# Vision tower on one core: third feed-forward's first transposes by pairs of tiles, smallest row sum inverted, raw projections' first transposes ahead of the last output tiles

## The chip, the cores and the metric

The kernel runs as one program on one core of a Trainium2 chip. The metric is the device time of an execution in microseconds. TensorE (PE) multiplies and transposes, VectorE (DVE), ScalarE (ACT) and GpSimd (POOL) do elementwise work, SyncE (SP) issues DMAs. The engines run their own instruction queues in order and meet at semaphores.

## What is computed

Sixteen images of 3x128x128 become 1024 tokens of width 192. A token block (patch embedding, layer norm, position table, feed-forward, windowed softmax attention, feed-forward) is followed by a quantized attention and a third feed-forward with masked weights, each behind a layer norm and with a residual sum:

```python
h = _L0_tok_ref(x, ...)
h = h + _L0_attn_ref(_layernorm(h, axis=-1), L0_attn_w_in, L0_attn_w_out)
h = h + _L0_ffn_ref(_layernorm(h, axis=-1), L0_ffn_w_fc, ...)

# _L0_attn_ref; every fake_quant takes one scale from the largest magnitude of its whole input
qkv = jnp.einsum('bsd,ed->bse', x, wq_in)
q, k, v = jnp.split(qkv, 3, axis=-1)
...
scores = fake_quant(jnp.einsum('bhqd,bhkd->bhqk', q, k) / jnp.sqrt(Dh))
attn = fake_quant(jax.nn.softmax(scores, -1))
ctx = fake_quant(...)
r = fake_quant(jnp.einsum('bsd,ed->bse', ctx, wq_out)) + fake_quant(x)
rn = (r - mean) / jnp.sqrt(var + BN_EPS)
return fake_quant(rn)

# _L0_ffn_ref
h = new_gelu(jnp.einsum('bte,he->bth', x, w_fc * C0) + b_fc * c0b)
out = jnp.einsum('bth,eh->bte', h, w_proj * C1) + b_proj * c1b
```

## The kernel before

The 1024 tokens are eight tiles of 128, used as four pairs ("duos", index `u`) and as two halves (`h`) of four tiles. Features are 192 wide and go to PE as 128 + 64 rows; a value of 32 bits is split into a high and a low half of 16 bits (`hl`, index `z`), so a hidden tile of a feed-forward takes five products of 512 columns (`hidden`) and an output tile three products for each of six hidden tiles (`out_tokens`, 36 for a pair of tiles).

The order of the work is written out by hand. `task_list()` names every group that PE writes into one of the eight PSUM banks; group number n uses bank n mod 8. PE's `begin` asserts that its program follows this list and waits until the engine that reads the group eight places earlier is through (`drained`); `end` counts `task_done` up. A reader waits with `full` until `task_done` has passed its group's number, so a group is seen as done only when all groups ahead of it in the list are done. Each engine's own program is straight-line code: what is written first waits first.

`hold_clock(n)` writes n products of 512 columns into a bank that nobody reads ("fillers"): they only keep PE occupied.

*Raw projections* (end of the second feed-forward, begin of the quantized attention). PE makes the output tiles `ff2b` of duos 0 to 3. DVE adds them to the residual (`second_add`, L1252), takes statistics (L890, L893), POOL makes the reciprocal deviation (L454, L455), DVE normalises (`norm`, L899) into `xn` (printed xr), ACT takes the high half of `xn` (L586) and DVE the low half (L931, semaphore `xs3_ready`, printed vd). With both duos of a half ready, PE transposes the half (`stack`, groups `aT`, L1558 and L1562: 16 transposes into two banks); for half 0 ACT copies both banks to `xt` (L739, L754), for half 1 ACT one and DVE the other (L1311). Then PE makes raw q and k of the half (`raw_qk`, L1904) and raw v (L1586); ACT copies them out (L745, L749) and DVE takes maxima (L1274). DVE's program has, after the low halves of duos 0 and 1: the sums and statistics of duos 2 and 3, then `norm(2)`, a maximum, the low half of 2, `norm(3)`, a maximum, the low half of 3, two maxima of half 0, and the copy L1311. ACT's has: the two copies of half 0, the high half of 2, two q copies, the high half of 3, two k copies.

*Row sums*. ACT makes the exponentials of 12 heads in the order `SOFTMAX_HEADS` (L794, `s_exp`). For the heads whose number in that order is in `FOLDED`, POOL adds the two halves of each row block (L506) and DVE sums the 32 folded values for each of 8 blocks (L1383); for the others DVE sums 64 values straight. DVE inverts the sums (L1388), takes the largest inverse over heads and blocks (L1401), PE transposes that column across partitions (`spread("prob")`, L1576), DVE reduces it (L884) and scales.

*Third feed-forward*. The groups `back` give the quantized result, DVE adds it to the residual (`third_sum`, L1467), and the same chain of statistics, norm, high and low halves follows, duos 0 and 1 first. PE transposes half 0 (`cT`, two banks): ACT copies three quarters of the data from the first bank (L849), DVE the rest from the second (L1477). Then come the hidden tiles 0 to 3 of half 0, the transposes of half 1, hidden tiles 4 and 5, and half 1's hidden tiles between the output tiles `ff2c`. ACT takes the GELU of every hidden tile (L574, order fixed), the high halves of hidden tiles 1, 3 and 5 (L564, after GELU 2, 4 and 5), and `between` says after which GELU it copies half 1's stack.

Of the kernel before, what the change touches and what calls it, by code (L numbers as in the profile page):

```python
# [21 lines left out]
ALU = mybir.AluOpType  # L22
ACT = mybir.ActivationFunctionType
AX = mybir.AxisListType
# [13 lines left out]
HALF = T // HALVES  # L38
# [23 lines left out]
def task_list():  # L62
# [4 lines left out]
    def stack(s, h):  # L67
        return [(s, h, c) for c in range(2)]
# [41 lines left out]
    def raw(kind, h):  # L110
        return [(kind, h, c) for c in range(CHUNKS)]

    t += [("ff2b", 2), ("ff2b", 3)] + raw("aT", 0) + raw("aq", 0) + raw("ak", 0)
# [9 lines left out]
    t += stack("cT", 0) + first[:4] + stack("cT", 1) + first[4:]  # L123
# [24 lines left out]
FOLDED = [0, 1, 2, 3, 4, 5, 6, 7, 8, 10]  # L148
# [3 lines left out]
def build_tower(nc, x, patch_w, consts, mix, rows, cols, ff1_w, ff2_w, qkv_w, proj_w,  # L152
                w_in, w_out, w_fc, w_proj, out):
    with ExitStack() as ctx:
# [190 lines left out]
        def full(eng, *name):  # L345

            eng.wait_ge(task_done, TASK[name] + 1)
            return banks[TASK[name] % BANKS]
# [5 lines left out]
        def over(ap, n):  # L354

            return ap.unsqueeze(1).to_broadcast([ap.shape[0], n, ap.shape[1]])

        def half(h):
            return slice(h * HALF, (h + 1) * HALF)
# [171 lines left out]
        def _(act):  # L531
# [315 lines left out]
            def third_stack(h):  # L847
                bank = full(act, "cT", h, 0)
                act.activation(xt[:, 1:3, half(h)], bank[:, :].bitcast(F16).rearrange("p (z t) -> p z t", z=2),  # L849
                               ACT.Copy).then_inc(s["xt_ready"], 1)  # L850

            third_stack(0)
            for u in (2, 3):
                third_input(u)
            for h in range(HALVES):
                gelu("ff1c", h, b0_col, pm[:, 6:7], pm[:, 5:6],
                     between=lambda m: third_stack(1) if (h, m) == (0, 2) else None)

        @block.vector
        def _(dve):  # L860
# [13 lines left out]
            def need(n):  # L874
                dve.wait_ge(s["dve_step"], n)
# [523 lines left out]
            need(inverses(8, HEADS, row_sums(10, HEADS)))  # L1399

            dve.tensor_reduce(amc[:, 7:8], rinv[:], AX.XY, ALU.max).then_inc(s["amax_part"], 1)  # L1401
            gathered("prob")
            link(dve.tensor_scalar(sca[:, 18:19], amg[:, 7:8], TINY, 1.0 / QMAX, ALU.max, ALU.mult))
# [71 lines left out]
            def third_stack(h):  # L1475
                bank = full(dve, "cT", h, 1)
                dve.tensor_copy(xt[:, 0, half(h)], bank[:, 0:HALF // 2].bitcast(F16)).then_inc(s["xtb_ready"], 1)  # L1477

            for h in range(HALVES):
                if h == 0:  # L1480
                    for u in (0, 1):
                        third_sum(u)
                        third_stats(u)
                else:
                    third_sum(2)
                    third_sum(3)
                    third_stack(0)
                    third_stats(2)
                    third_stats(3)
                for u in (2 * h, 2 * h + 1):  # L1490
                    norm(u, 2 * DUOS, "xn3_ready")
                for u in (2 * h, 2 * h + 1):
                    low_input(u, DUOS)
# [11 lines left out]
            split_hidden(pm[:, 5:6], lambda m: third_stack(1) if m == 1 else None)  # L1505
# [5 lines left out]
        def _(pe):  # L1511
# [37 lines left out]
            def stack(stage, h, xs, ready=lambda u: None):  # L1549
# [15 lines left out]
                end(last[1])  # L1565

# [345 lines left out]

            out_tokens("ff2b", 3, ff2_hl, 2 * FM)
            normalised_stack(0)
            hold_clock(3)
# [116 lines left out]
            hold_clock(15)  # L2032

            pe.wait_ge(s["fcw_ready"], 2)
            pe.wait_ge(s["xs3_ready"], 6)
            stack("cT", 0, xs_b)
# [3 lines left out]
            hidden("ff1c", 0, fc_hl, range(0, 4))  # L2040
            pe.wait_ge(s["xs3_ready"], 8)
            stack("cT", 1, xs_b)
            hidden("ff1c", 0, fc_hl, range(4, FM))
# [86 lines left out]
```

## Time and profile before

| | |
|---|---|
| three runs | 238.06, 238.91 (median), 239.70 us |
| profiled execution | 237.7 us, span 235.9 us, mean granted clock 0.964 |
| PE | 207.4 us busy (88%), 1962 products |
| DVE | 193.3 us busy (82%), 437 instructions |
| ACT | 143.9 us busy (61%), 228 |
| POOL | 56.0 us busy (24%), 90 |

A busy share is an average over stages; it counts PE's fillers as busy. Whether an engine holds up the end is read from who waits for it in each stage. Times inside the trace are microseconds from the start of the span.

### The profile page before, as it was taken

Reading aid. Unit: us, or ns where it says so; the run is one execution under the profiler, and the core shown is the slowest. Engines: PE = TensorE matmul, PEld = TensorE weight load, DVE = VectorE, ACT = ScalarE, POOL = GpSimd, SP = SyncE. Lnnn points to the kernel's source line nnn. Section 1 sums busy time; section 2 is a strip of 40 time slices with the busy share of each in tenths; the row PEclk is TensorE's granted clock in tenths of the full one; section 3 lists DMA queues with packets and bytes.
Section 4 is the critical chain, followed back from the end, with each engine's and each line's share of the span. In section 5 each row is a group of like instructions: output and inputs, shape, how many; then the busy total and the mean of one; then the engine's idle time right before and its main releaser. Section 6 shows DMA issues by size and latency. Waiting matters only on the chain.

```text
span 235.9 us, 4964 instructions
## 1 busy us (share of the span) xinstructions
PE 207.4 (88%) x1962; PEld 132.7 (56%) x1962; DVE 193.3 (82%) x437; ACT 143.9 (61%) x228; POOL 56.0 (24%) x90
## 2 busy tenths in 40 slices
PE   8898999999999999999999977987779406999995
PEld 4897444536646889754887545432345103344785
DVE  0499899989698795879788888989898796888952
ACT  4116699346339877669443787979784394259630
POOL 7012300060110033030112305347360101330700
PEclk9999999999999999999999999799999955899999
DMA  6999402000000000000000000000000000000013
GB/s 208 381 410 266 159 0 68 35 0 4 0 3 0 3 4 3 0 0 3 0 3 0 1 3 1 4 0 3 0 0 3 0 0 3 1 0 0 3 33 103
DMA packets 4811, 10.07 MB, mean 43 GB/s; under 512 B 857, under 2 KB 2457, under 8 KB 4788
## 3 DMA queue, kind: packets, MB, share of 16 engines
q1 hardware_dynamic: 4644, 9.74, 12.3%
q8 instruction: 16, 0.26, 0.5%
q14 instruction: 7, 0.06, 0.1%
q10 hardware_dynamic: 144, 0.01, 0.0%
HBM read 8.96 MB, written 0.79 MB: 41 GB/s over the span
## 4 chain that ended last, share of the span: by engine, by line
PE 53%; DVE 27%; ACT 11%; issue 4%; DMA 2%; POOL 1%; SPq 1%; DVEq 0%; POOLq 0%; ACTq 0%
PE bank L1608 10%; PE bank L1597 9%; PE bank L1540 6%; DVE hh L967 3%; PE bank L1586 3%; PE bank L1904 2%; DVE hh L1409 2%; PE bank L1664 2%; PE bank L1637 2%; DMA x_sb<-in_x 2%; PE bank L1701 2%; PE bank L1558 2%; PE bank L1723 2%; ACT x_sb L794 2%; PE bank L1576 1%
## 5 line engine op out<-in xcount | busy, mean ns | idle before, releaser
L1597 PE MATMUL bank<-xt,ff_hl 128*128 128x512 f16 x120 | 27.3, 379 | 0.2 <-ACT xt L555 0.2
L1540 PE MATMUL bank<-ff_hl,eye 128*128 128x512 f16 (+1 forms) x95 | 26.2, 402 | 0.0
L574 ACT ACTIVATE pt<-bank,cols_sb,pw 128x512 f32<-128x512 f32 x24 | 17.9, 772 | 11.0 <-PE bank L1597 11.0
L1597 PEld LDWEIGHTS bank<-xt,ff_hl 128*128 128x128 f16 x120 | 11.5, 98 | 13.2 <-ACT xt L555 0.7
L1664 PE MATMUL bank<-wp_sb,x_sb 128*128 128x192 f32 x96 | 16.5, 329 | 0.8 <-DMA x_sb<-in_x 0.8
L967 DVE SCALAR_TENSOR_TENSOR hh<-pt,pw,hh 128x512 f16<-128x512 f32 x24 | 17.0, 746 | 0.2
L1576 PE MATMUL bank<-const_sb,amc 128*128 128x128 f32 x19 | 4.8, 304 | 14.0 <-DVE amc L1455 9.0
L1664 PEld LDWEIGHTS bank<-wp_sb,x_sb 128*128 128x128 f32 x96 | 15.7, 191 | 1.6 <-DMA wp_sb<-in_patch_w 1.1
L1540 PEld LDWEIGHTS bank<-ff_hl,eye 128*128 128x128 f16 x95 | 9.6, 106 | 9.8 <-issue 3.6
L454 POOL TENSOR_SCALAR var_eps<-mv 128x2 f32<-128x2 f32 x12 | 2.9, 238 | 50.2 <-DVE mv L893 50.2
L1597 PE MATMUL bank<-xt,fc_hl 128*128 128x512 f16 x60 | 13.6, 379 | 0.3 <-ACT xt L849 0.3
L967 DVE SCALAR_TENSOR_TENSOR hh<-pt,pm,hh 128x512 f16<-128x512 f32 x12 | 10.0, 860 | 3.6 <-ACT hh L564 3.4
L1608 PE MATMUL bank<-ff_hl,hh 128*128 128x192 f16 x144 | 12.5, 246 | 0.0
L1608 PE MATMUL bank<-pj_hl,hh 128*128 128x192 f16 x144 | 12.5, 246 | 0.0
L1608 PEld LDWEIGHTS bank<-ff_hl,hh 128*128 128x128 f16 x144 | 11.9, 98 | 0.9 <-DVE hh L967 0.2
L1608 PEld LDWEIGHTS bank<-pj_hl,hh 128*128 128x128 f16 x144 | 11.9, 98 | 0.9 <-DVE hh L967 0.2
L1576 PEld LDWEIGHTS bank<-const_sb,amc 128*128 128x128 f32 x19 | 2.3, 137 | 17.8 <-DVE amc L1455 9.2
L574 ACT ACTIVATE pt<-bank,b_col,pm 128x512 f32<-128x512 f32 x12 | 8.8, 774 | 4.9 <-PE bank L1597 4.9
L628 ACT ACTIVATE x_sb<-x_sb 128x512 f32<-128x512 f32 x12 | 7.0, 632 | 7.2 <-DVE x_sb L1094 7.1
L474 POOL TENSOR_TENSOR x_sb<-x_sb,rmax 128x512 f32<-128x512 f32 x4 | 4.2, 1042 | 29.8 <-DVE rmax L1102 29.8
L564 ACT ACTIVATE hh<-pt,pw 128x512 f16<-128x512 f32 x14 | 9.7, 720 | 0.1
L1597 PEld LDWEIGHTS bank<-xt,fc_hl 128*128 128x128 f16 x60 | 5.7, 98 | 7.1 <-ACT xt L849 0.8
(284 smaller groups left out, 517.7 us busy)
## 6 DMA issues: line engine op xcount, KB each, us to landing
x_sb<-in_x SPq DMA_DIRECT2D x7, 384.0 KB, 7.7
wide_in<-in_ff_w SPq DMA_DIRECT2D x1, 768.0 KB, 7.3
wide_in<-in_w_fc SPq DMA_DIRECT2D x1, 768.0 KB, 4.2
wp_sb<-in_patch_w SPq DMA_DIRECT2D x2, 288.0 KB, 3.7
wide_out<-in_ff_w SPq DMA_DIRECT2D x1, 576.0 KB, 9.7
win_sb<-in_w_in SPq DMA_DIRECT2D x1, 576.0 KB, 11.8
wide_out<-in_w_proj SPq DMA_DIRECT2D x1, 576.0 KB, 3.7
out<-xr SPq DMA_DIRECT2D x3, 192.0 KB, 2.2
```

The source lines that it names most:

```text
L564: act.activation(hh[:, 0, n % FM, half(h)], g32[:, n % PAIRS, :], ACT.Identity, scale=up).then_inc(s["hhi_ready"], 1)
L574: act.activation(g32[:, n % PAIRS, :], bank[:, :], ACT.Gelu_apprx_tanh, bias=bias[:, m:m + 1], scale=scale).then_inc(s["g_ready"], 1)
L628: act.activation(v, v, ACT.Exp).then_inc(s["exp_ready"], 1)
L794: act.activation(S[:, i, :], bank[:, :], ACT.Exp, scale=sca[:, 16:17]).then_inc(s["s_exp"], 1)
L967: dve.scalar_tensor_tensor(out=hh[:, 1, m, half(h)], in0=g32[:, n % PAIRS, :], scalar=up, in1=hh[:, 0, m, half(h)], op0=ALU.mult, op1=ALU. ...
L1409: dve.tensor_tensor(s16[:, i, :].rearrange("p (a k) -> p a k", k=WIN), S[:, i, :].rearrange("p (a k) -> p a k", k=WIN), bc(rinv[:, SOFTMAX ...
L1540: pe.matmul(banks[(at[0] + ahead) % BANKS][:, 0:columns], eye16[:], w2, start=True, stop=True)
L1576: ins = pe.transpose(bank[:, 128 * (j - a):128 * (j - a) + 128], amc[:, j:j + 1].to_broadcast([128, 128]), eye)
L1586: ins = pe.matmul(bank[:, D * i:D * i + D], lhs(2 * u + i, c), w(c), start=c == 0, stop=c == chunks - 1)
L1597: ins = pe.matmul(bank[:, :], w[:, z, c, 128 * m:128 * m + 128], xt[:, k, half(h)], start=n == 0, stop=n == len(products) - 1)
L1608: ins = pe.matmul(area, hh[:, a, m, 128 * t:128 * t + 128], w[:, b, m, :], start=start and m == ms[0] and n == 0, stop=stop and m == ms[-1 ...
L1664: ins = pe.matmul(bank[:, D * (t % 2):D * (t % 2) + D], x_sb[:, t, 128 * k:128 * k + 128], wp_sb[:, k, :], start=k == 0, stop=k == KP - 1)
```

## The change

There are three parts. In the raw projections PE's transposes of half 0 stand ahead of the output tiles of duo 3, and three fillers are dropped. In the row sums head number 11 is folded by POOL too, the smallest sum is found and inverted alone for the reduction, and the inverses of the last four heads are made after the signal to PE. In the third feed-forward half 0 is transposed by duos, each into a bank of its own with all three parts of its 256 tokens (`quarter_stack`); ACT copies the first, DVE the second, the latter ahead of `third_sum(3)`; hidden tile 4 comes ahead of the transposes of half 1, ACT copies half 1's stack after GELU 3 instead of GELU 2, and there are 14 fillers instead of 15.

```diff
-    t += [("ff2b", 2), ("ff2b", 3)] + raw("aT", 0) + raw("aq", 0) + raw("ak", 0)
+    t += [("ff2b", 2)] + raw("aT", 0) + [("ff2b", 3)] + raw("aq", 0) + raw("ak", 0)
...
-    t += stack("cT", 0) + first[:4] + stack("cT", 1) + first[4:]
+    t += stack("cT", 0) + first[:5] + stack("cT", 1) + first[5:]
...
-FOLDED = [0, 1, 2, 3, 4, 5, 6, 7, 8, 10]
+FOLDED = [0, 1, 2, 3, 4, 5, 6, 7, 8, 10, 11]
...
+        def quarter(h, r):
+            return slice(h * HALF + r * HALF // 2, h * HALF + (r + 1) * HALF // 2)
+
+        def turned_quarter(bank):
+
+            return bank[:, 0:3 * HALF // 4].bitcast(F16).rearrange("p (k t) -> p k t", k=3)
...
# ACT
-            third_stack(0)
+            bank = full(act, "cT", 0, 0)
+            act.activation(xt[:, :, quarter(0, 0)], turned_quarter(bank), ACT.Copy).then_inc(s["xt_ready"], 1)
...
-                     between=lambda m: third_stack(1) if (h, m) == (0, 2) else None)
+                     between=lambda m: third_stack() if (h, m) == (0, 3) else None)
...
# DVE
-            need(inverses(8, HEADS, row_sums(10, HEADS)))
-
-            dve.tensor_reduce(amc[:, 7:8], rinv[:], AX.XY, ALU.max).then_inc(s["amax_part"], 1)
+            need(row_sums(10, HEADS))
+            need(mark(dve.tensor_reduce(amc[:, 63:64], rsum[:], AX.XY, ALU.min)))
+            dve.reciprocal(amc[:, 7:8], amc[:, 63:64]).then_inc(s["amax_part"], 1)
+            rest = mark(dve.reciprocal(rinv[:, 8:HEADS, :], rsum[:, 8:HEADS, :]))
             gathered("prob")
+            need(rest)
...
+            def third_quarter():
+                bank = full(dve, "cT", 0, 1)
+                dve.tensor_copy(xt[:, :, quarter(0, 1)], turned_quarter(bank)).then_inc(s["xtb_ready"], 1)
...
                     third_sum(2)
+                    third_quarter()
                     third_sum(3)
-                    third_stack(0)
...
# PE
+            def quarter_stack(stage, r, xs):
+
+                bank = turned_quarter(begin(stage, 0, r))
+                for z in range(2):
+                    for i in range(2):
+                        pe.transpose(bank[:, 1 + z, 128 * i:128 * i + 128], xs[:, 2 * r + i, z, LOW:D], eye16[:])
+                for i in range(2):
+                    for z in range(2):
+                        ins = pe.transpose(bank[LOW * z:LOW * z + LOW, 0, 128 * i:128 * i + 128], xs[:, 2 * r + i, z, 0:LOW],
+                                           eye16[:])
+                end(ins)
...
+            normalised_stack(0)
             out_tokens("ff2b", 3, ff2_hl, 2 * FM)
-            normalised_stack(0)
-            hold_clock(3)
             pe.wait_ge(s["wq_ready"], 1)
...
-            hold_clock(15)
+            hold_clock(14)
 
             pe.wait_ge(s["fcw_ready"], 2)
-            pe.wait_ge(s["xs3_ready"], 6)
-            stack("cT", 0, xs_b)
+            for r in range(2):
+                pe.wait_ge(s["xs3_ready"], r + 5)
+                quarter_stack("cT", r, xs_b)
...
-            hidden("ff1c", 0, fc_hl, range(0, 4))
-            pe.wait_ge(s["xs3_ready"], 8)
-            stack("cT", 1, xs_b)
-            hidden("ff1c", 0, fc_hl, range(4, FM))
+            hidden("ff1c", 0, fc_hl, range(0, 5))
+            stack("cT", 1, xs_b, lambda u: pe.wait_ge(s["xs3_ready"], u + 7))
+            hidden("ff1c", 0, fc_hl, range(5, FM))
```

PE at the raw projections, before (L1608 are output tiles, L1558 and L1562 transposes, L1540 fillers, L1904 raw q and k):

```order
L1608 MATMUL bank<-ff_hl,hh 128x192 x72
L1558 MATMUL bank<-eye,vd 128x128 x4
L1562 MATMUL bank<-eye,vd 64x128 x4
L1558 MATMUL bank<-eye,vd 128x128 x4
L1562 MATMUL bank<-eye,vd 64x128 x4
L1540 MATMUL bank<-ff_hl,eye 128x512 x3
L1904 MATMUL bank<-xt,win_q 96x512 x12
```

and in the changed kernel (L1634 are output tiles, L1572 and L1576 transposes, L1930 raw q and k):

```order
L1634 MATMUL bank<-ff_hl,hh 128x192 x36
L1572 MATMUL bank<-eye,vd 128x128 x4
L1576 MATMUL bank<-eye,vd 64x128 x4
L1572 MATMUL bank<-eye,vd 128x128 x4
L1576 MATMUL bank<-eye,vd 64x128 x4
L1634 MATMUL bank<-ff_hl,hh 128x192 x36
L1930 MATMUL bank<-xt,win_q 96x512 x12
```

The second 36 output products moved behind the 16 transposes, and the fillers are gone. DVE's rows at this place are the same in both.

ACT at the third feed-forward, before (L586 high half of the input, L849 copies of a stack, L574 GELU, L564 high half of a hidden tile):

```order
L586 ACTIVATE vd<-xr 128x2x192 x2
L849 ACTIVATE xt<-bank 128x2x512
L586 ACTIVATE vd<-xr 128x2x192 x2
L574 ACTIVATE pt<-bank,b_col,pm 128x512 x3
L849 ACTIVATE xt<-bank 128x2x512
L564 ACTIVATE hh<-pt,pm 128x512
L574 ACTIVATE pt<-bank,b_col,pm 128x512 x2
```

and in the changed kernel (L593, L860 and L856 for the two copies, L581, L571):

```order
L593 ACTIVATE vd<-xr 128x2x192 x2
L860 ACTIVATE xt<-bank 128x3x256
L593 ACTIVATE vd<-xr 128x2x192 x2
L581 ACTIVATE pt<-bank,b_col,pm 128x512 x3
L571 ACTIVATE hh<-pt,pm 128x512
L581 ACTIVATE pt<-bank,b_col,pm 128x512
L856 ACTIVATE xt<-bank 128x2x512
```

The copy of half 1's stack moved behind a high half and a fourth GELU, and the first copy has 768 columns instead of 1024.

## Rows read from the trace of the kernel before

**Rows 1.** The page: granted clock in 40 slices, and the last chain's shares.

```profile
PEclk9999999999999999999999999799999955899999
...
PE 53%; DVE 27%; ACT 11%; issue 4%; DMA 2%; POOL 1%; SPq 1%; DVEq 0%; POOLq 0%; ACTq 0%
```

**Rows 2.** Timeline, PE, raw projections: start us, us, engine line op out<-in xcount [idle<-releaser].

```profile
121.22 6.28 PE L1608 MATMUL bank<-ff_hl,hh 128*128 128x192 f16 x72
...
127.33 0.39 PE L1558 MATMUL bank<-eye,vd 128*128 128x128 f16 x4
...
130.09 2.76 PE L1904 MATMUL bank<-xt,win_q 128*96 128x512 f16 x12 [0.82 <-ACT xt L754]
...
135.87 2.76 PE L1904 MATMUL bank<-xt,win_q 128*96 128x512 f16 x12
```

**Rows 3.** Timeline, DVE, raw projections.

```profile
124.30 1.24 DVE L931 TENSOR_TENSOR vd<-xr,vd 128x384 f16<-128x384 f32 x2
...
127.54 0.62 DVE L1252 SCALAR_TENSOR_TENSOR x<-bank,pw,x1p 128x384 f32<-128x384 f32 x1 [0.54 <-PE bank L1608]
...
130.75 0.67 DVE L899 TENSOR_SCALAR xr<-x,mv,rstd 128x192 f32<-128x192 f32 x2
...
132.63 0.56 DVE L931 TENSOR_TENSOR vd<-xr,vd 128x384 f16<-128x384 f32 x1 [0.62 <-ACT vd L586]
...
135.36 0.41 DVE L1311 COPY xt<-bank 128x512 f16<-128x512 f16 x1
```

**Rows 4.** Timeline, ACT, raw projections.

```profile
130.94 1.24 ACT L745 ACTIVATE yt<-bank 96x512 f32<-96x512 f32 x2 [0.70 <-PE bank L1904]
...
132.08 0.51 ACT L586 ACTIVATE vd<-xr 128x384 f16<-128x384 f32 x1
```

**Rows 5.** Timeline, POOL, DVE and PE, end of the row sums.

```profile
163.94 3.62 POOL L506 TENSOR_TENSOR pt<-x_sb 128x256 f32<-128x256 f32 x5 [0.76 <-ACT x_sb L794]
...
169.29 0.25 DVE L1401 TENSOR_REDUCE amc<-rinv 128x1 f32<-128x96 f32 x1
...
169.59 0.13 PEld L1576 LDWEIGHTS bank<-const_sb,amc 128*128 128x128 f32 x1 [1.82 <-DVE amc L1401]
...
169.96 0.29 DVE L884 TENSOR_REDUCE amg<-bank 128x1 f32<-128x128 f32 x1 [0.42 <-PE bank L1576]
```

**Rows 6.** Groups by form, DVE: busy us, mean ns of one | idle before, releaser.

```profile
L1383 DVE TENSOR_REDUCE rsum<-pt 128x8 f32<-128x256 f32 x10 | 3.6, 410 | 0.2 <-POOL pt L506 0.2
...
L1404 DVE RECIPROCAL sca<-sca 128x1 f32<-128x1 f32 x1 | 0.2, 164 | 0.0
...
L1477 DVE COPY xt<-bank 128x512 f16<-128x512 f16 x2 | 0.8, 422 | 0.3 <-PE bank L1562 0.3
```

**Rows 7.** Timeline, all engines, third feed-forward.

```profile
203.63 1.23 DVE L931 TENSOR_TENSOR vd<-xr,vd 128x384 f16<-128x384 f32 x2
...
204.97 0.38 PE L1558 MATMUL bank<-eye,vd 128*128 128x128 f16 x4 [0.39 <-issue]
...
206.53 0.61 DVE L890 BATCH_NORM_STATS2 stats<-x 128x6 f32<-128x192 f32 x2
...
207.03 4.49 PE L1597 MATMUL bank<-xt,fc_hl 128*128 128x512 f16 x20 [0.35 <-ACT xt L849]
...
210.68 2.10 ACT L574 ACTIVATE pt<-bank,b_col,pm 128x512 f32<-128x512 f32 x3
...
212.55 5.57 PE L1597 MATMUL bank<-xt,fc_hl 128*128 128x512 f16 x25
...
212.66 1.02 ACT L849 ACTIVATE xt<-bank 128x1024 f16<-128x1024 f16 x1
...
214.18 1.45 ACT L574 ACTIVATE pt<-bank,b_col,pm 128x512 f32<-128x512 f32 x2
```

**Rows 8.** Timeline, PE and DVE, the 23 fillers before the scores' reduction.

```profile
148.95 6.41 PE L1540 MATMUL bank<-ff_hl,eye 128*128 128x512 f16 x23
...
153.86 0.16 DVE L1354 TENSOR_REDUCE amc<-amc 128x1 f32<-128x7 f32 x1
```

More of the change, by code:

```diff
@@ L845, in _, with third_stack @@
                 third_input(u)
-            def third_stack(h):
-                bank = full(act, "cT", h, 0)
-                act.activation(xt[:, 1:3, half(h)], bank[:, :].bitcast(F16).rearrange("p (z t) -> p z t", z=2),
+            def third_stack():
+                bank = full(act, "cT", 1, 0)
+                act.activation(xt[:, 1:3, half(1)], bank[:, :].bitcast(F16).rearrange("p (z t) -> p z t", z=2),
                                ACT.Copy).then_inc(s["xt_ready"], 1)
-            third_stack(0)
+            bank = full(act, "cT", 0, 0)
+            act.activation(xt[:, :, quarter(0, 0)], turned_quarter(bank), ACT.Copy).then_inc(s["xt_ready"], 1)
             for u in (2, 3):
@@ L1473, in third_stats, with third_stack @@
                 stats_of(x3, u)
-            def third_stack(h):
-                bank = full(dve, "cT", h, 1)
-                dve.tensor_copy(xt[:, 0, half(h)], bank[:, 0:HALF // 2].bitcast(F16)).then_inc(s["xtb_ready"], 1)
+            def third_quarter():
+                bank = full(dve, "cT", 0, 1)
+                dve.tensor_copy(xt[:, :, quarter(0, 1)], turned_quarter(bank)).then_inc(s["xtb_ready"], 1)
+            def third_stack():
+                bank = full(dve, "cT", 1, 1)
+                dve.tensor_copy(xt[:, 0, half(1)], bank[:, 0:HALF // 2].bitcast(F16)).then_inc(s["xtb_ready"], 1)
             for h in range(HALVES):
@@ L1503, in output @@
                                          op1=ALU.add).then_inc(s["out_ready"], 1)
-            split_hidden(pm[:, 5:6], lambda m: third_stack(1) if m == 1 else None)
+            split_hidden(pm[:, 5:6], lambda m: third_stack() if m == 1 else None)
             split_hidden(pm[:, 5:6], lambda m: output(0) if m == 3 else None)
```

## The prediction

> **What bounds the kernel now.** I read the page first, then the chain that ended last, then timelines of the three places that the change touches, and the windows view for the clock. Four fifths of the last chain are PE and DVE work [rows 1]: no engine is the bound alone, they hand the path to and fro, so each place has to be read for who is waited for. The time here is that of the profiled execution, 237.7 us with a span of 235.9; the median of the runs shown is 238.91, 1.2 above it.
>
> At the first place (raw projections) PE runs two groups of output products back to back from 121.22, the transposes at 127.33, three fillers, and then waits 0.82 us for ACT's copy before the raw q and k products of half 0 at 130.09; those of half 1 start at 135.87 [rows 2]. The reader should look at what releases that second start: DVE's copy L1311 ends at 135.77, 0.10 earlier [rows 3]. DVE's queue up to it is nearly unbroken from 127.54, where it took the last output tiles (L1252, released by PE), with one wait of 0.62 us for ACT in it. DVE is therefore the path here; PE's holes are filled with fillers that nobody needs.
>
> At the second place DVE ends its row sums, inverts them, takes the largest inverse (169.29, 0.25 us) and PE starts the transposition at 169.59 [rows 5]. Nothing runs beside it that could be late instead: DVE is the path.
>
> At the third place the first transposes start at 204.97, the first hidden products at 207.03 after ACT's copy, and the second half's products can start 10 products after 212.55 [rows 7]. From 207.03 PE has no hole up to the end of the chain, so whatever holds PE there is paid in full.
>
> **The change, part by part. Raw projections.** The first L1608 group of 36 takes half of 121.22 to 127.33, about 3.0, and ends near 124.4 (a 0.2 us hole for its last hidden tile lies in that). The transposes now come next and wait for DVE's second low half, which ends at 124.30 + 1.24 = 125.54 [rows 3]. So PE waits 1.15 us, transposes from 125.6 to 126.7 (1.1, the gap between the end of the twenty products and 212.55 in [rows 7], the same 16 transposes), and the last output tiles run 126.7 to 129.7. PE itself comes out ahead: the raw products start at 129.7 rather than 130.09, 0.4 earlier, and ACT's two copies are hidden behind the output tiles.
>
> But the waiting transposes have the output tiles queued behind them, and DVE's L1252 needs these tiles: it cannot start at 127.54, it starts at about 129.7 + 0.15 = 129.87, 2.33 us later. DVE's order is not changed, so both remaining normalisations stand behind it. The second of them (L899, 130.75 to 131.42) moves to 133.08 to 133.75. ACT's input copy after it stood at 132.08 because ACT was then busy with its q copies (from 130.94, after 0.70 us of waiting for PE [rows 4]); it had 0.66 us in hand after DVE, and starts now at 133.79. DVE's low half L931 thus moves from 132.63 to 134.35, by 1.7 and not 2.33: the wait of 0.62 [rows 3] absorbs the rest. Behind it come two maxima and the copy L1311, with no wait among them, then the half-1 products: 135.87 becomes 137.6. Cost: **+1.7 us**. Ends: +2.3 if nothing is absorbed, +1.4 if ACT's copy also starts earlier than I have it. The dropped three fillers are worth nothing on this path. PE stands idle meanwhile, about 1.15 us at 124.4 and 2 us before the half-1 transposes.
>
> **Smallest row sum.** POOL adds one fold: its five in a row take 3.62 from 163.94, 0.72 each, so the eleventh ends at 167.56 + 0.72 = 168.28 [rows 5]. DVE sums it in 0.41, takes the minimum in 0.25 (the row at 169.29, same size) and inverts one column in 0.16 [rows 6]; with 0.04 between dependent instructions (DVE to PE it is 0.05, 169.54 to 169.59): 168.32, 168.73, 169.02, 169.22, and PE at 169.27 against 169.59. Gain: **-0.3 us**. The inverses of the last heads now run while PE transposes, in the 0.42 us in which DVE waited before 169.96; a second such inversion of 32 values fits to within a few hundredths, and would cost about 0.1 if it didn't. Ends: -0.5 and -0.1.
>
> **Third feed-forward.** One filler fewer frees PE 0.2 us earlier, at 204.37; the first pair of tiles is there at 203.63 + 0.62 = 204.25, so the first quarter runs from 204.42 and the second ends at 205.6. ACT copies the first, DVE the second. The DVE copy has 768 columns where the row has 512 in 0.42 [rows 6]: the ends are 0.42 and twice that, 0.84; I take 0.63, in proportion, since the type and the inner step are those of the row. It ends at 206.28 and the hidden products start at 206.35, 0.7 before 207.03. That is the gain as written. The Trainium skill ("VectorE: DVE Perf Modes", Walkthrough: the 8-slice pipeline in each mode) keeps two results a cycle for 16-bit data with unit step and has one a cycle as the fallback; by its figures the copy would be about 0.55 in the first case, an estimate, and 0.95 in the second, which would put the products' start at 206.27 or 206.67.
>
> It does not reach the end, because the copy of the second half's input moved too. Before, ACT ran three GELUs from 210.68, then that copy at 212.66 [rows 7], done a microsecond before PE had use for it. Now five hidden tiles precede the second stack and one follows, and ACT's order is three GELUs, a high half, a fourth GELU, then the copy. On DVE the quarter's copy stands ahead of the last sum, so the statistics start at 206.75 and not 206.53, and all behind them, up to ACT's first GELU, comes 0.2 later: 210.88. Four GELUs at 1.98 / 3 = 0.66 make 2.64, the high half and the copy 214.18 - 212.66 = 1.52 from start to start, and 0.1 of tail: copy done at 215.15, PE at 215.2. PE is through with its five tiles, stack and sixth tile at 206.35 + 25 x 0.22 + 1.1 + 5 x 0.22 = 214.05 and waits 1.1 us. Before, the same products started at 212.55 + 10 x 0.216 = 214.7. Cost: **+0.5 us**. Ends: +0.3 and +0.7 by the copy's two ends; -0.7 if ACT does not hold PE.
>
> **The sum** is 1.7 - 0.3 + 0.5 = +1.9: 239.6 for an execution like the profiled one, 240.8 against the median. The ends together, 1.4 - 0.5 + 0.3 and 2.3 - 0.1 + 0.7, give 240.1 to 241.8.
>
> **The rivals.** *As the change is written*: PE is the path at all three places, the late L1252 is hidden, and -0.4 - 0.3 - 0.7 = -1.4 gives 237.5. For it speaks the 0.82 us wait before 130.09; against it, that 135.77 on DVE releases 135.87. *Only the third place pays*: ACT's copy comes in time after all, and 1.7 - 0.3 - 0.7 = +0.7 gives 239.6; it needs ACT to save over 1.1 us between 210.7 and 215.2.
>
> *The fillers before the scores get cheaper*: the 23 fillers from 148.95 end near 155.2 while DVE was ready at 154.02 [rows 8]. The granted clock fell to half in that slice (the 7 in the page's row [rows 1]), after a stretch of waits and small products. At the 0.216 of [rows 7] for products of this width 23 fillers take 5.0, PE is ready by 153.95, DVE releases, and the gain is 155.2 - 154.05 = 1.15. A later arrival can put the slow stretch elsewhere: 240.8 - 1.15 = 239.65. The same sensitivity is in the runs of before, 1.6 us apart, so part of it averages out.
>
> *The clock falls in the raw projections*: PE gets two new holes of 1.15 and 2 us there. If the half-1 products (2.76 us) run at 1.2 instead of 2.4 GHz they cost up to 2.8 more; a slow stretch like that of the 7 in [rows 1] is 0.3 of a slice of 5.9 us times two, 3.5 us long, and costs half of itself: about +1.7, so 242.5. Against it: PE idled 1.8 us before 169.59 with no fall in that slice. It decides once the fall comes before 137.6. The Trainium skill ("TensorE: Matmul & The Clock Gate", Part 1: The HAM clock gate) has the array throttled to half its clock after idling and given it back by activity; by that rule the holes are where to look.
>
> **How the numbers follow.** The forecast has 0.55, the third place alone 0.08, the cheaper fillers 0.15, the fallen clock 0.12, the change as written 0.07, and 0.03 is left for something unseen. The range of 8 in 10, 239.0 to 242.5, takes in the forecast's ends, the two cases at 239.6 and most of the fallen clock; the forecast's own range is 240.1 to 241.8. One per cent of 238.91 is 2.4 us, about what a measurement of this kernel tells from no change. Slower by more (above 241.3): the fallen clock and a quarter of the forecast, 0.12 + 0.13, and 0.02 of the unseen: 0.27. Faster by more than that needs an unseen cause: 0.03. The rest, 0.70, is within 1%.
>
> **What would show it.** In the changed profile: the transposes of the raw stage start within 0.1 of DVE's second low half and PE shows a hole over 1 us before them; L1252's counterpart is released by PE 2.3 us later in respect of the first output group; PE then waits about 2 us for DVE before the half-1 transposes. PE starts the prob transposition about 0.9 us after POOL's last fold ends. In the third feed-forward the hidden products start 0.7 earlier in respect of the first normalised pair, and PE waits about 1.1 us for ACT's stack copy ahead of the second half. The forecast is wrong if that wait is absent, if DVE's wait before L1252 is short, or if the granted clock shows a new slow stretch between the output tiles and the qkv reduction.

## The result, and the profile after

The changed kernel takes 240.35 us (median of 22 runs, 238.57 to 242.73), the kernel before 237.71 on the same chips (22 runs, 236.54 to 240.22). The ratio is 1.0097, 95% interval 1.0076 to 1.0119: slower by 1%, 2.3 us. The ratio is not the quotient of the two medians, which differ by 2.6 us, and it leaves out runs over 1.5% above the fastest of their kernel (four of the changed kernel, 242.28 to 242.73, and one of the kernel before). Differences in us below are worked out from the ratio where nothing else is said. The profiled execution has 239.75 us with a span of 238.0, against 237.7 and 235.9, so 2.1 us more.

The page of the changed kernel: span, granted clock in 40 slices, and the last chain's shares.

```profile
span 238.0 us, 4959 instructions
...
PEclk9999999999999999999999889999999955999999
...
PE 47%; DVE 33%; ACT 11%; issue 5%; DMA 2%; POOL 1%; SPq 1%; DVEq 0%; ACTq 0%; POOLq 0%
```

PE has lost 6 points of the last chain and DVE has won them [rows 1]. The slice of low clock near the middle has gone (the 7) and two 8s stand a little ahead of where it was.

The changed kernel's timeline at the raw projections (start us, us, engine line op; L1634 output tiles, L1572 transposes, L1260 DVE's sum, L907 normalisation, L593 ACT's high half, L939 DVE's low half, L1612 raw v, L1930 raw q and k):

```profile
123.90 1.24 DVE L939 TENSOR_TENSOR vd<-xr,vd 128x384 f16<-128x384 f32 x2
...
125.20 0.40 PE L1572 MATMUL bank<-eye,vd 128*128 128x128 f16 x4 [1.06 <-DVE vd L939]
...
126.32 3.14 PE L1634 MATMUL bank<-ff_hl,hh 128*128 128x192 f16 x36
...
129.50 0.62 DVE L1260 SCALAR_TENSOR_TENSOR x<-bank,pw,x1p 128x384 f32<-128x384 f32 x1 [2.90 <-PE bank L1634]
...
133.38 0.52 ACT L593 ACTIVATE vd<-xr 128x384 f16<-128x384 f32 x1 [0.24 <-DVE xr L907]
...
133.94 0.56 DVE L939 TENSOR_TENSOR vd<-xr,vd 128x384 f16<-128x384 f32 x1
...
134.55 0.40 PE L1572 MATMUL bank<-eye,vd 128*128 128x128 f16 x4 [2.07 <-DVE vd L939]
...
136.13 2.10 PE L1612 MATMUL bank<-win_q,xt 128*128 128x192 f16 x12
...
136.67 0.41 DVE L1319 COPY xt<-bank 128x512 f16<-128x512 f16 x1
...
138.36 2.75 PE L1930 MATMUL bank<-xt,win_q 128*96 128x512 f16 x12
```

Times of two executions are best compared from a mark inside the stage, since this one reaches it 0.4 us earlier. The mark is the start of DVE's two low halves, 124.30 before [rows 3] and 123.90 now. From it DVE's sum L1260 comes after 5.60 instead of 3.24, 2.36 later, with a wait of 2.90 us on PE; the last low half after 10.04 instead of 8.33, 1.71 later; the half-1 products after 14.46 instead of 11.57, 2.89 later. The last number has two parts. DVE's copy, which would release these products, starts 12.77 after the mark instead of 11.06, 1.71 later. But PE is not ready when it ends at 137.08: raw v (L1612) takes 2.10 us here. What that is, the windows of the changed kernel show (window; its length and the busy us of PE, its weight loads, DVE, ACT and POOL, in brackets their instructions; granted clock; DMA share; GB/s):

```profile
132.00:133.00 1.00, 0.49 (x3) 0.00 (x0) 0.87 (x4) 1.00 (x3) 0.20 (x1) 1.00 0.00 0
...
134.00:135.00 1.00, 0.45 (x8) 0.35 (x8) 1.00 (x2) 0.87 (x2) 0.38 (x1) 0.92 0.00 0
135.00:136.00 1.00, 1.00 (x12) 0.59 (x12) 1.00 (x2) 0.12 (x1) 0.99 (x1) 0.50 0.00 0
...
137.00:138.00 1.00, 1.00 (x8) 0.95 (x7) 0.25 (x2) 0.49 (x1) 0.00 (x0) 0.50 0.03 8
138.00:139.00 1.00, 1.00 (x6) 0.59 (x5) 0.96 (x4) 0.49 (x1) 0.00 (x0) 0.87 0.00 0
```

PE idles from 132.5 to 134.5, the clock falls to its lower level, 1.2 GHz, in the window from 134 (mean 0.92) and comes back in that from 138 (0.87): a stretch of 3.4 us. The transposes and raw v run in this stretch; in another kernel with the same order (below) L1586, the same work, takes 1.16 at the upper level, and the products start 0.10 after the copy's end and not 1.28. That is the second part, 1.2 us.

The changed kernel's timeline from the scores' reduction to the row sums (L1554 fillers, L1362 DVE's last maximum, L1365 DVE's row maxima, L1602 PE's transposition for a reduction, L892 its reading, L513 POOL's folds, L1410 the inverses of the last heads):

```profile
151.08 5.14 PE L1554 MATMUL bank<-ff_hl,eye 128*128 128x512 f16 x23
...
156.36 0.16 DVE L1362 TENSOR_REDUCE amc<-amc 128x1 f32<-128x7 f32 x1
...
156.43 1.21 DVE L1365 TENSOR_REDUCE rmax<-x_sb 128x16 f32<-128x1024 f32 x1
...
156.57 0.32 PE L1602 MATMUL bank<-const_sb,amc 128*128 128x128 f32 x1 [0.35 <-DVE amc L1362]
...
157.56 0.28 DVE L892 TENSOR_REDUCE amg<-bank 128x1 f32<-128x128 f32 x1
...
159.31 0.39 PE L1972 MATMUL bank<-x_sb,eye 128*128 128x512 f16 x1 [0.69 <-DVE rmax L1373]
...
165.93 4.31 POOL L513 TENSOR_TENSOR pt<-x_sb 128x256 f32<-128x256 f32 x6 [0.76 <-ACT x_sb L801]
...
171.09 0.33 DVE L1410 RECIPROCAL rinv<-rsum 128x32 f32<-128x32 f32 x1
...
171.23 0.32 PE L1602 MATMUL bank<-const_sb,amc 128*128 128x128 f32 x1 [0.97 <-DVE amc L1409]
...
171.59 0.29 DVE L892 TENSOR_REDUCE amg<-bank 128x1 f32<-128x128 f32 x1 [0.17 <-PE bank L1602]
```

The 23 fillers take 5.14 us and not 6.41 [rows 8]: PE now waits for DVE and the reduction starts 0.05 us after DVE's maximum. Yet DVE reads it only at 157.56, when its row maxima are done. From the maximum to the first product behind it 2.95 us pass, 3.48 before (153.86 [rows 8] to 157.34): 0.53 won. That product in the kernel before:

```profile
157.34 0.39 PE L1947 MATMUL bank<-x_sb,eye 128*128 128x512 f16 x1
```

At the row sums 5.30 us pass from POOL's last run of folds to PE's transposition, 5.65 before [rows 5]: 0.35 won; the inverses L1410 end at 171.42, ahead of L892 at 171.59.

The changed kernel's timeline in the third feed-forward (L939 low halves, L1487 DVE's copy, L898 its first statistics, L1623 hidden products, L856 ACT's copy for the second half, L1634 the first output tiles):

```profile
205.29 1.24 DVE L939 TENSOR_TENSOR vd<-xr,vd 128x384 f16<-128x384 f32 x2
...
207.25 0.56 DVE L1487 COPY xt<-bank 128x768 f16<-128x768 f16 x1 [0.20 <-PE bank L1589]
...
207.91 5.56 PE L1623 MATMUL bank<-xt,fc_hl 128*128 128x512 f16 x25 [0.16 <-issue]
...
208.25 0.61 DVE L898 BATCH_NORM_STATS2 stats<-x 128x6 f32<-128x192 f32 x2
...
216.75 3.41 PE L1623 MATMUL bank<-xt,fc_hl 128*128 128x512 f16 x15 [1.08 <-ACT xt L856]
...
220.00 3.13 PE L1634 MATMUL bank<-pj_hl,hh 128*128 128x192 f16 x36
```

and the same output tiles in the kernel before:

```profile
217.95 3.13 PE L1608 MATMUL bank<-pj_hl,hh 128*128 128x192 f16 x36
```

From the start of the low halves the hidden products begin after 2.62 us instead of 3.40 [rows 7], 0.78 earlier. PE then waits 1.08 us for ACT's copy ahead of the second half, and the first output tiles start after 14.71 instead of 14.32 (from 203.63 to 217.95): 0.39 lost. The account of the two profiled executions: -0.40 on arrival, +2.89 raw projections, -0.53 scores, -0.35 row sums, +0.39 third feed-forward make +2.0, against 2.1 more span.

### The profile page after: what moved, and what is told of

Its sections match the earlier page's. It is cut to its first block, busy times and chain, and to the rows that moved or that the text cites. A ratio compares the mean times of both kernels' runs of the same rounds, so it can differ in the third digit from the quotient of the medians.

```text
span 238.0 us, 4959 instructions
## 1 busy us (share of the span) xinstructions
PE 206.3 (87%) x1958; PEld 132.8 (56%) x1958; DVE 193.4 (81%) x438; ACT 144.1 (61%) x228; POOL 57.1 (24%) x91
## 4 chain that ended last, share of the span: by engine, by line
PE 47%; DVE 33%; ACT 11%; issue 5%; DMA 2%; POOL 1%; SPq 1%; DVEq 0%; ACTq 0%; POOLq 0%
PE bank L1634 9%; PE bank L1623 8%; PE bank L1612 3%; DVE hh L975 3%; PE bank L1554 3%; DVE amc L1359 3%; DVE hh L1419 2%; PE bank L1690 2%; PE bank L1663 2%; DMA x_sb<-in_x 2%; PE bank L1727 2%; PE bank L1602 2%; PE bank L1749 2%; ACT x_sb L801 2%; PE bank L1773 1%
## 5 line engine op out<-in xcount | busy, mean ns | idle before, releaser
L1623 PE MATMUL bank<-xt,ff_hl 128*128 128x512 f16 x120 | 27.3, 379 | 0.2 <-ACT xt L562 0.2
L581 ACT ACTIVATE pt<-bank,cols_sb,pw 128x512 f32<-128x512 f32 x24 | 17.9, 773 | 11.0 <-PE bank L1623 11.0
L1554 PE MATMUL bank<-ff_hl,eye 128*128 128x512 f16 (+1 forms) x91 | 23.4, 379 | 0.0
L1623 PEld LDWEIGHTS bank<-xt,ff_hl 128*128 128x128 f16 x120 | 11.5, 98 | 13.2 <-ACT xt L562 0.7
L1602 PE MATMUL bank<-const_sb,amc 128*128 128x128 f32 x19 | 4.9, 307 | 14.0 <-DVE amc L1465 9.0
L1623 PE MATMUL bank<-xt,fc_hl 128*128 128x512 f16 x60 | 13.8, 379 | 1.2 <-ACT xt L856 1.1
L1554 PEld LDWEIGHTS bank<-ff_hl,eye 128*128 128x128 f16 x91 | 8.9, 103 | 7.9 <-issue 1.1
L975 DVE SCALAR_TENSOR_TENSOR hh<-pt,pm,hh 128x512 f16<-128x512 f32 x12 | 10.7, 922 | 3.0 <-ACT hh L571 2.8
L1634 PE MATMUL bank<-ff_hl,hh 128*128 128x192 f16 x144 | 12.7, 246 | 0.0
L1634 PE MATMUL bank<-pj_hl,hh 128*128 128x192 f16 x144 | 12.5, 246 | 0.0
L1634 PEld LDWEIGHTS bank<-ff_hl,hh 128*128 128x128 f16 x144 | 11.9, 98 | 1.0 <-DVE hh L975 0.2
L1634 PEld LDWEIGHTS bank<-pj_hl,hh 128*128 128x128 f16 x144 | 11.9, 98 | 0.9 <-DVE hh L975 0.2
L1602 PEld LDWEIGHTS bank<-const_sb,amc 128*128 128x128 f32 x19 | 2.3, 137 | 18.1 <-DVE amc L1465 9.2
L593 ACT ACTIVATE vd<-xr 128x384 f16<-128x384 f32 x8 | 4.2, 523 | 13.5 <-DVE xr L907 13.5
L581 ACT ACTIVATE pt<-bank,b_col,pm 128x512 f32<-128x512 f32 x12 | 8.9, 776 | 5.2 <-PE bank L1623 5.2
L1623 PEld LDWEIGHTS bank<-xt,fc_hl 128*128 128x128 f16 x60 | 5.6, 98 | 8.2 <-ACT xt L856 1.6
## 6 DMA issues: line engine op xcount, KB each, us to landing
win_sb<-in_w_in SPq DMA_DIRECT2D x1, 576.0 KB, 13.6
```

The costliest lines, as they stand in the source:

```text
L581: act.activation(g32[:, n % PAIRS, :], bank[:, :], ACT.Gelu_apprx_tanh, bias=bias[:, m:m + 1], scale=scale).then_inc(s["g_ready"], 1)
L975: dve.scalar_tensor_tensor(out=hh[:, 1, m, half(h)], in0=g32[:, n % PAIRS, :], scalar=up, in1=hh[:, 0, m, half(h)], op0=ALU.mult, op1=ALU. ...
L1554: pe.matmul(banks[(at[0] + ahead) % BANKS][:, 0:columns], eye16[:], w2, start=True, stop=True)
L1602: ins = pe.transpose(bank[:, 128 * (j - a):128 * (j - a) + 128], amc[:, j:j + 1].to_broadcast([128, 128]), eye)
L1623: ins = pe.matmul(bank[:, :], w[:, z, c, 128 * m:128 * m + 128], xt[:, k, half(h)], start=n == 0, stop=n == len(products) - 1)
L1634: ins = pe.matmul(area, hh[:, a, m, 128 * t:128 * t + 128], w[:, b, m, :], start=start and m == ms[0] and n == 0, stop=stop and m == ms[-1 ...
```

## The experiments

The theory is that DVE's queue behind the late output tiles costs 1.7 us in every execution, ACT's late copy turns 0.8 won into 0.4 lost, and the row sums win 0.35; what the clock does in PE's holes and fillers comes on top. The rivals are that the clock alone makes the raw stage's loss, or that PE alone is the path. All ratios are to the kernel before, run beside it on the same chip.

### One part at a time

**Raw projections alone**, the kernel before with

```diff
-    t += [("ff2b", 2), ("ff2b", 3)] + raw("aT", 0) + raw("aq", 0) + raw("ak", 0)
+    t += [("ff2b", 2)] + raw("aT", 0) + [("ff2b", 3)] + raw("aq", 0) + raw("ak", 0)
...
+            normalised_stack(0)
             out_tokens("ff2b", 3, ff2_hl, 2 * FM)
-            normalised_stack(0)
-            hold_clock(3)
```

Expected:

> Only the raw projections' part of the change, on the kernel before. Theory (DVE's queue behind the last output tiles is the path, +1.7 us, and a clock that falls in the new PE holes adds about 1 us in some executions): +1.7 to +2.7 us, ratio 1.007 to 1.011. Rival (PE is the path and the last output tiles are hidden): -0.4 us, ratio 0.998. In the trace DVE's copy of the half-1 transposes ends about 1.7 us later than before, measured from the last output group but one.

Measured: 240.9 us against 237.91, ratio 1.0122 (1.0078 to 1.0165), +2.9 us, above the expected 1.007 to 1.011. Its timeline (the line numbers are some 8 to 26 lower than the changed kernel's: L931, L1586, L1311 and L1904 are its low halves, raw v, DVE's copy and the raw q and k products, L1540 the fillers, L1354 DVE's maximum, L1576 the transposition for the reduction, L1946 the first product behind it):

```profile
124.51 1.23 DVE L931 TENSOR_TENSOR vd<-xr,vd 128x384 f16<-128x384 f32 x2
...
136.27 1.16 PE L1586 MATMUL bank<-win_q,xt 128*128 128x192 f16 x12
...
137.26 0.41 DVE L1311 COPY xt<-bank 128x512 f16<-128x512 f16 x1
...
137.77 2.76 PE L1904 MATMUL bank<-xt,win_q 128*96 128x512 f16 x12
...
151.04 7.31 PE L1540 MATMUL bank<-ff_hl,eye 128*128 128x512 f16 x23
...
155.77 0.16 DVE L1354 TENSOR_REDUCE amc<-amc 128x1 f32<-128x7 f32 x1
...
158.19 0.27 PE L1576 MATMUL bank<-const_sb,amc 128*128 128x128 f32 x1
...
160.33 0.39 PE L1946 MATMUL bank<-x_sb,eye 128*128 128x512 f16 x1
```

Here the clock stays at its upper level through the holes (raw v takes 1.16), and the half-1 products come 13.26 after the mark instead of 11.57: 1.69 later, 0.10 after DVE's copy ends. The rival with PE as the path is out. But this execution has its loss elsewhere too: the fillers take 7.31 us, the reduction starts 2.26 us after DVE's maximum, and 4.56 us pass to the first product instead of 3.48. That is 1.1 us more; with the 1.7 it makes 2.8 of the 3.0 us by which this span, 238.9, is longer.

**Row sums alone**: `FOLDED` with 11, the minimum, the one inversion, the late inverses, as in the change.

> Only the row sums' part. Theory (DVE is the path from the last exponential to the reduction, and the late inverses lie under PE's transposition): -0.33 us, ratio 0.9986. Rival (POOL's eleventh fold is late and DVE waits for it, or the gain is taken back behind): 0 or above. In the trace the 12 products of inverse and exponential follow POOL's last fold.

Measured: 237.33 against 237.91, ratio 0.9971 (0.9938 to 1.0005). By time alone the gain is not told from nothing. For the stage the trace shows it: POOL's last folds start at 165.31 and PE's transposition at 170.62, 5.31 us, as in the changed kernel, 0.34 less than before.

```profile
165.31 4.31 POOL L506 TENSOR_TENSOR pt<-x_sb 128x256 f32<-128x256 f32 x6 [0.76 <-ACT x_sb L794]
...
170.62 0.32 PE L1578 MATMUL bank<-const_sb,amc 128*128 128x128 f32 x1 [0.97 <-DVE amc L1401]
```

**Third feed-forward alone**, as in the change.

> Only the third feed-forward's part. Theory (first hidden products 0.7 earlier, then PE waits 1.1 us for ACT's late copy): +0.4 us, ratio 1.0017. Rival (what is gained at the start reaches the end): -0.7 us, ratio 0.997. The trace shows PE's wait ahead of the second half's products under the theory and none under the rival.

Measured: 238.48 against 237.91, ratio 1.0025 (0.999 to 1.0061), by time not told from no change, but above the rival's 0.997. In its timeline the wait for ACT's copy is there (the products of the second half), and the output tiles start 14.71 us after the low halves (203.32 to 218.03), as in the changed kernel; the rival is out.

```profile
214.78 3.41 PE L1621 MATMUL bank<-xt,fc_hl 128*128 128x512 f16 x15 [1.08 <-ACT xt L856]
```

### ACT's copy in its old place

The third feed-forward's part alone, with ACT's copy after GELU 2 again:

```diff
-                     between=lambda m: third_stack() if (h, m) == (0, 3) else None)
+                     between=lambda m: third_stack() if (h, m) == (0, 2) else None)
```

> The third feed-forward's part alone, but ACT copies the second half's transposes after GELU 2, as before the change, and not after GELU 3. Theory (ACT's place for that copy alone takes the gain back): PE does not wait, -0.65 us against the kernel before and -1.0 against the part as it was made. Rival (PE waits for something else there, the later second transposes or DVE's copy): no better than the part as it was made, +0.4 us.

Measured: 237.02 against 237.91, ratio 0.9959 (0.9925 to 0.9992), -1.0 us. The interval stays clear of 1 by little; the trace has the mechanism:

```profile
202.51 1.23 DVE L939 TENSOR_TENSOR vd<-xr,vd 128x384 f16<-128x384 f32 x2
...
211.87 1.02 ACT L856 ACTIVATE xt<-bank 128x1024 f16<-128x1024 f16 x1
...
211.90 4.49 PE L1621 MATMUL bank<-xt,fc_hl 128*128 128x512 f16 x20
...
216.22 3.13 PE L1632 MATMUL bank<-pj_hl,hh 128*128 128x192 f16 x36
```

PE goes from the transposes into twenty products without a hole, ACT's copy beside them, and the output tiles start 13.71 us after the low halves, 0.61 less than before and 1.00 less than with the copy after GELU 3. In the profile of a later version (below), where the first transposes start 0.67 after the low halves and not 1.00 as here, the gain is 0.87. One argument of one line was all that stood between this part's gain and its loss.

### Filling PE's holes

The changed kernel with fillers in the two new holes:

```diff
+            hold_clock(4)
             normalised_stack(0)
             out_tokens("ff2b", 3, ff2_hl, 2 * FM)
...
             raw_qk(0)
-            hold_clock(2)
+            hold_clock(10)
```

> The changed kernel with its two new PE holes filled: 4 fillers ahead of the first raw transposes and 10 instead of 2 ahead of the second ones, about as long as the holes (0.9 of 1.1 us, 2.1 of 2.5). Theory (DVE's order costs 1.7 us whatever the clock does; the fallen clock adds about 1.2 in the executions in which it falls): granted clock 1.00 throughout 130 to 140 us, the half-1 products released by DVE's copy, 0.5 to 1.2 us faster than the changed kernel but still 1.0 to 1.8 above the kernel before, ratio 1.004 to 1.008. Rival (the clock is all of the raw stage's loss): back at the kernel before or under it, ratio 0.999. Rival (the clock has no part): no change against the changed kernel, ratio 1.010.

Measured: 239.72 against 237.08, ratio 1.0106 (1.0061 to 1.0152), no better than the changed kernel's 1.0097. The expected 1.004 to 1.008 is missed; by time it came out as the rival in which the clock has no part (1.010), though the interval takes in the upper half of the expected range too.

```profile
124.49 1.23 DVE L939 TENSOR_TENSOR vd<-xr,vd 128x384 f16<-128x384 f32 x2
...
132.48 2.32 PE L1554 MATMUL bank<-ff_hl,eye 128*128 128x512 f16 x10
...
137.76 2.76 PE L1930 MATMUL bank<-xt,win_q 128*96 128x512 f16 x12
```

PE's waits for DVE in the two holes are down to 0.20 and 0.34 us, the clock stays up there, and the half-1 products still come 13.27 us after the mark: the 1.7 us are DVE's, whatever the clock does. That the clock is the whole loss is out. How much the fall costs the changed kernel's median is not settled: with 6 runs the interval holds both no gain and the 0.5 us expected at least. In the profiles of three other kernels with the same holes, or nearly (the raw part alone, the same with 16 fillers, and the next kernel), the clock did not fall at this place, so the 1.2 us of the changed kernel's profile are shown for that one execution.

### DVE's order

The changed kernel, with DVE's work on duo 2 ahead of its wait for the last output tiles:

```diff
             second_sum(2)
-            second_sum(3)
             norm(2, DUOS, "xn_ready")
             normal_maxima(59, 1, 1)
             low_input(2, 0)
+            second_sum(3)
             norm(3, DUOS, "xn_ready")
```

> The changed kernel, but on DVE the normalisation, maximum and low half of duo 2 stand ahead of the sum of duo 3, which waits for the last output tiles; no PE instruction moves. Theory (DVE's order behind that wait is the path): that work fills DVE's wait of 2.9 us, and the normalisation of duo 3 comes 0.4 us earlier, bound then by its own statistics; 0.4 to 0.6 us faster than the changed kernel, ratio about 1.008. It can't undo the loss, since duo 3's own sum is still 2.3 late. Rival (PE or the clock is the path): no change, 1.010.

Measured: 239.64 against 237.08, ratio 1.0088 (1.0056 to 1.0121); by time not told apart from the changed kernel.

```profile
123.87 1.23 DVE L939 TENSOR_TENSOR vd<-xr,vd 128x384 f16<-128x384 f32 x2
...
132.16 0.67 DVE L907 TENSOR_SCALAR xr<-x,mv,rstd 128x192 f32<-128x192 f32 x2 [1.14 <-POOL rstd L462]
...
136.66 2.76 PE L1930 MATMUL bank<-xt,win_q 128*96 128x512 f16 x12
```

In the trace it is told: in the program no PE instruction has moved against the changed kernel, and the products come 12.79 us after the mark, 0.48 less than the 13.27 of the filled version and the 13.26 of the raw part alone, where the clock was up too. DVE's wait is gone (L1260 starts at 129.47 with none), and the normalisation of duo 3 now waits for POOL's reciprocal deviation. So DVE's queue is the path: its order has 0.5 of the 1.7 us, and 1.2 stay, since duo 3's own sum is late.

### Fewer fillers before the scores' reduction

The profiles show three kinds of executions here. From DVE's last maximum to the first product behind the reduction pass 2.95 us where the clock stays up (changed kernel, third part alone), 3.48 where it is low for 3.4 us (before; two more such profiles have 3.39 and 3.49), and 4.56, 4.97 and 4.86 where it is low for 6.8 us (raw part alone, row sums alone, DVE's order). To price this, the kernel before with

```diff
-            hold_clock(23)
+            hold_clock(16)
```

> The kernel before with 16 fillers instead of 23 ahead of the scores' reduction. It prices the late fillers: the prediction had 1.15 us for it. The two traces say less: DVE's row maxima of 1.2 us start as soon as its last maximum is out, so the reduction is read at the earliest when these end, 155.14 in the trace of before against 155.57, about 0.45 us earlier in executions whose clock falls there and 0 in others. Expected -0.1 to -0.45 us, ratio 0.998 to 1.000; with the prediction's price -0.6 to -1.15, ratio 0.995 to 0.9975; if fewer fillers let the clock fall behind them, slower.

Measured: 237.34 against 237.08, ratio 0.9997 (0.997 to 1.0024). The time does not move by the ratio (the median is 0.3 us higher), but the spread does: 12 runs between 236.75 and 238.04, where 6 of the 28 runs of before lie from 238.8 to 239.9. The prediction's 1.15 us is out; in this profile 2.96 us pass (153.74 to 156.70), with a low clock of 3.4 us in it.

**The raw part with 16 fillers**, to see its cost without the long fillers:

> Only the raw projections' part, with 16 instead of 23 fillers ahead of the scores' reduction. Theory (1.7 us from DVE's order in every execution; the rest of the +2.9 measured with 23 fillers is the half-clock fillers and a fallen clock in the holes): +1.7 to +2.2 us against the kernel before, ratio 1.007 to 1.009. Rival (the raw part costs 2.9 us by itself): ratio 1.012 as with 23 fillers.

Measured: 239.79 against 237.37, ratio 1.0072 (1.0041 to 1.0103): +1.7 us, the theory's number. The interval reaches from +1.0 to +2.4 and leaves 2.9 out; it overlaps with that of the raw part alone, and the two medians differ by 2.4 us, so by time this is support and no proof. In its profile the clock stays up in the holes and the fillers, and the half-1 products come 13.27 us after the mark. Here the 12 runs are not in one group: six lie from 240.0 to 240.6, all with a mean granted clock of 0.95, and six from 238.4 to 239.6. So the raw part has a spread that the late fillers do not explain.

### A version that beats both

The row sums' part, the third feed-forward's part with ACT's copy after GELU 2, and the raw projections as before:

> The row sums' part and the third feed-forward's part with ACT's second copy after GELU 2, raw projections as before. If the parts add up: -0.33 and -0.65 to -0.9, so -1.0 to -1.2 us against the kernel before, ratio 0.995 to 0.996. If they take from each other (the earlier arrival loses its gain to the clock in the third feed-forward): -0.3 to -0.7.

Measured: 236.4 against 237.08, ratio 0.9973 (0.9936 to 1.0011), short of the expected 0.995 to 0.996. In the trace the third feed-forward's gain is there in full, 13.45 us from the low halves to the output tiles (203.26 to 216.71), 0.87 less than before. By time it is not told from no change: 4 of its 12 runs lie from 238.1 to 238.6, the others from 235.5 to 236.5.

The same with 16 fillers:

> The row sums' part, the third feed-forward's part with ACT's second copy after GELU 2, and 16 instead of 23 fillers ahead of the scores' reduction. Theory (the upper group of times, about 2 us above the lower, comes from executions in which the clock stays at half through these fillers, so that the reduction waits for them): the lower group stays at that of the version with 23 fillers and the upper group is pulled down by up to 7 fillers at 0.43 us, but no further than DVE's own readiness, about 2 us; median -0.9 to -1.3 us against the kernel before, ratio 0.994 to 0.996, no time above 237.5. Rival (the upper group comes from elsewhere): times still fall in two groups 2 us apart.

Measured: 236.13 against 237.37, ratio 0.9933 (0.9903 to 0.9964), 1.6 us faster than the kernel before (the medians differ by 1.2). The 12 runs lie between 235.76 and 237.02, in one group. Its profile has the long stretch of low clock in these fillers, and it does little:

```profile
149.11 5.86 PE L1554 MATMUL bank<-ff_hl,eye 128*128 128x512 f16 x16
...
153.90 0.16 DVE L1362 TENSOR_REDUCE amc<-amc 128x1 f32<-128x7 f32 x1
...
156.95 0.39 PE L1973 MATMUL bank<-x_sb,eye 128*128 128x512 f16 x1
```

The 16 fillers end 0.9 us after DVE's maximum, inside its row maxima, and 3.05 us pass to the first product instead of 4.6 to 5.0.

### Runs of like clock

In each of the twelve profiles the clock is low for 13.6 or 17.1 us between 187 and 207 us. A mean granted clock of 0.970 or 0.971 over a span of 235 us is 13.6 to 14.1 us at half rate, so a run with this clock, if its late stretch is like that of the profiles, has hardly any low stretch besides: none in the holes and none in the fillers. Such runs, against those of the kernel before with the same clock on the same chip, and the sum of what the traces show:

| | runs | difference of the means | from the traces |
|---|---|---|---|
| changed kernel, holes filled | 2 | +1.7 us | 1.7 - 0.35 + 0.4 = +1.75 |
| raw part, 16 fillers | 2 | +1.7 | +1.7 |
| changed kernel, DVE's order | 2 | +1.3 | 1.2 - 0.35 + 0.4 = +1.25 |
| row sums alone | 4 | -0.5 | -0.35 |
| third feed-forward alone | 3 | +0.4 | +0.4 |
| the same, copy after GELU 2 | 6 | -0.8 | -0.6 |
| rows and third part, copy after GELU 2 | 3 | -1.3 | -0.35 - 0.87 = -1.2 |

The runs are few (8 to 12 of the kernel before, within 0.5 to 1.0 us of each other), but all seven agree with the traces within 0.2 us. A longer late stretch has a price as well: in the three profiles where it lasts 17.1 us it reaches into the third feed-forward, and the output tiles come 0.35 (row sums alone), 0.42 (raw part with 16 fillers) and 0.67 us later (DVE's order) than in profiles of the same stage with 13.6.

## Why the prediction was right, and where not

It said 240.8 us against a median of 238.91, +1.9 us, in a range of 239.0 to 242.5, and within 1% at 0.70; measured are 240.35 and +2.3 us by the ratio, 0.97%. That 240.8 and 240.35 lie so near is in part luck: the 238.91 it started from is 1.2 above the median of 22 runs, 237.71, and the slowdown was forecast 0.4 us too small.

*Raw projections, +1.7*: right in mechanism and size. DVE's sum was 2.36 later (predicted 2.33), ACT's idle time absorbed 0.65, the last low half came 1.71 later, the products 1.69 later where the clock stayed up. PE waited 1.06 and 2.07 us in the two holes (1.15 and 2). The two kernels that move only fillers or only DVE's order bear out that it is DVE's queue behind the late tiles: full holes give nothing of the 1.7 back, and the other order 0.48.

*Row sums, -0.3*: 0.35 and 0.34 in two traces. The late inverses were covered, as assumed, by 0.17 us.

*Third feed-forward, +0.5*: 0.39. The wait for ACT was 1.08 (1.1). The term mis-sized is DVE's copy: it took 0.56 and not 0.63 in proportion, and started 0.06 earlier than forecast, so the statistics came 0.06 later and not 0.2. Of the two estimates from the Trainium skill ("VectorE: DVE Perf Modes", Walkthrough: the 8-slice pipeline in each mode) the one with two results a cycle, about 0.55, agrees with the trace's 0.56; the one with one result a cycle, 0.95, does not. What the prediction left out is how cheap the mend is; its rival "only the third place pays" had 0.7 us for a copy in time, and the early copy measured 0.61 and 0.87.

*The cheaper fillers, 1.15 us*: the step that failed. It took the time from the end of the fillers to DVE's maximum as the price and left out what DVE does next: 1.2 us of row maxima stand between the maximum and the reading of the reduction, so at best 0.53 can be won. The other side was missed altogether: the low stretch can be twice as long, and then costs 1.1 to 1.5 us more than in the profile of before. With 16 fillers that side is gone, and the best version is 1.6 us faster than the kernel before.

*The clock falls in the raw projections, at 0.12*: it did, in the profiled execution, in the window from 134, and cost 1.2 us there (predicted 1.7 from a stretch of 3.5 us; it lasted 3.4). The rule drawn on there (the Trainium skill, "TensorE: Matmul & The Clock Gate", Part 1: The HAM clock gate: a throttled clock after idling) agrees with this profile, where the fall comes after 2.07 us of idle PE; in the profile of the raw part alone PE idles for 2.06 us at the same place and the clock stays up. In the forecast the two cases stood apart and it happened that both came in one execution, with opposite signs.

*The sum*: the three terms measure 1.7 - 0.35 + 0.4 = 1.75, and the runs of like clock of the filled version have +1.7. The measured 2.3 is 0.5 more, and 1.75 lies just under the ratio's interval (1.8 to 2.8). The changed kernel's three runs with a clock of 0.970 or 0.971 have a mean of 238.7 us, its eleven with 0.963 or 0.964 one of 240.1: 1.4 us more, where the kernel before has 0.2 to 0.5 more between the same clocks. This points to executions with a further low stretch as the source of the 0.5 us. Whether it is the holes, the fillers or the third feed-forward that pays in them is recorded for the profiled one alone, and stays open.

## What to carry to other kernels

Moving work ahead on an engine that waits also moves what stands behind it: ask which other engine takes the delayed result in the middle of its own fixed order, and read that queue up to the next handover; here 0.4 us for PE cost 1.7 us on DVE. When an early start is bought with a longer run before the next handover, place the copy of that handover anew: one GELU too late turned 0.8 us won into 0.4 lost. Fillers that keep the clock up stand in the queue too: give them no more than ends, at the lower clock too, before the engine that waits for the product behind them could read it. Here 16 did, though they ended 0.9 us after the signal, since DVE was busy for 1.2 us; other numbers were not tried.

## What the runs showed of the hardware

After the small products of the scores the granted clock stayed up in some profiles (third part alone), and was at its lower level for 3.4 us (before) or for 6.8 (row sums alone) in others, though these three programs are the same up to there. 23 fillers of 512 columns took 5.14, 6.25 to 6.5, or 7.3 to 7.8 us accordingly. The kernel's times fall in two groups about 2 us apart (22 of 28 runs of the kernel before from 236.7 to 237.7, the other 6 from 238.8 to 239.9); with 16 fillers, and the raw projections as before, there is one. Holes of 1.1 and 2.1 us on PE (1.1 and 1.6 in one kernel) let the clock fall in one of the four profiles of kernels that have them.
